# Two-layer message-passing kernel: 125-row transfers cut into 112 and 13 rows, and one group of on-chip tiles placed 64 bytes later

### Which function is being tuned?

```python
def layer0(node_feat, edge_feat, src, dst, ...):      # edge_feat: 20625 x 256
    e = relu(edge_feat @ We1 + be1) @ We2 + be2       # 256 -> 512 -> 256
    msg = relu(node_feat[src] + e)
    out_h = segment_sum(msg, dst, num_segments=625)
    return relu(((1 + eps) * node_feat + out_h) @ Wn1 + bn1) @ Wn2 + bn2

def layer1(x, src, dst, edge_attr, ...):              # edge_attr: 20625 x 64
    ei = concatenate([x[src], edge_attr], axis=-1)
    core = relu(ei @ W1 + b1) @ W2 + b2
    gate = sigmoid(ei @ Wg + bg)
    agg = segment_sum(gate * core, dst, num_segments=625)
    return layernorm(agg + x) * gamma + beta

x = layernorm(x + layer0(x, edge_attr_256, src, dst, ...))
x = layernorm(x + layer1(x, src, dst, edge_attr_64, ...))
```

### What was edited?

Each transfer of 125 rows is issued as two, one of the first 112 rows and one of the other 13: the load of `xn`, the store of `xtab`, the five stores of `ptab` and the five of `out`. The semaphores' targets grow accordingly. All are still issued by SyncE, except the 13-row parts of `out`, which GpSimd issues behind its last gather, and the 13-row part of the fifth tile of `ptab`, which ScalarE issues. In on-chip memory a filler of 64 bytes per partition is put ahead of `xg`, and the filler behind `onehot` is made 64 bytes smaller, so that `xg`, `mf_gate` (with `mf` and `gate`), `rf`, `low` and `onehot` begin 64 bytes later and everything behind them stays.

```diff
+ROW_PARTS = (slice(0, NP // 16 * 16), slice(NP // 16 * 16, NP))
...
         xl = sb("xl", [P, 2, KD, BLK], F32R)
+        sb("between", [P, 16])
         xg = sb("xg", [P, 2, TPB, 2 * D])
         mf_gate = sb("mf_gate", [P, 2, 2, TPB, D])
...
         onehot = sb("onehot", [P, 2, TPB, WIN], BF16)
-        sb("apart", [P, 48])
+        sb("apart", [P, 32])
         hh = sb("hh", [P, 2, KH, BLK], F32R)
...
-            sp.dma_start(xn[:, :, :], x.rearrange("(t p) d -> p t d", p=NP)).then_inc(s_x, 16)
+            for part in ROW_PARTS:
+                sp.dma_start(xn[part, :, :], x.rearrange("(t p) d -> p t d", p=NP)[part, :, :]).then_inc(s_x, 16)
             sp.dma_start(be2b[:, :], be2.partition_broadcast(P)).then_inc(s_x, 16)

             sp.wait_ge(xb2_ready, NT)
-            sp.dma_start(xtab.rearrange("(t p) d -> p t d", p=NP), xb2[:, :, :]).then_inc(s_xtab, 16)
+            for part in ROW_PARTS:
+                sp.dma_start(xtab.rearrange("(t p) d -> p t d", p=NP)[part, :, :], xb2[part, :, :]).then_inc(s_xtab, 16)
...
                 sp.wait_ge(p_done, t + 1)
-                sp.dma_start(ptab[t * NP:(t + 1) * NP, :], pt_head[:, t, :] if t < HEAD_TILES else pt_last).then_inc(s_ptab, 16)
+                p_rows = ptab[t * NP:(t + 1) * NP, :]
+                for part in ROW_PARTS[0:2 if t < HEAD_TILES else 1]:
+                    sp.dma_start(p_rows[part, :], pt_head[part, t, :] if t < HEAD_TILES else pt_last[part, :]).then_inc(s_ptab, 16)
...
                 sp.wait_ge(res_done[g], t - FIN_GROUPS[g][0] + 1)
-                sp.dma_start(out[t * NP:(t + 1) * NP, :], yn[:, t, :]).then_inc(s_out, 16)
+                sp.dma_start(out[t * NP:(t + 1) * NP, :][ROW_PARTS[0], :], yn[ROW_PARTS[0], t, :]).then_inc(s_out, 16)
             sp.wait_ge(s_out, 16 * NT)
+            sp.wait_ge(s_out_rest, 16 * NT)
...
-            pool.wait_ge(s_xtab, 16)
+            pool.wait_ge(s_xtab, 32)
...
-            pool.wait_ge(s_ptab, 16 * NT)
+            pool.wait_ge(s_ptab, 16 * 2 * NT)
             gather(1, 0, ptab, 2 * D)
             for b in range(1, NBLK):
                 gather(1, b, ptab, 2 * D)
+            for g, t in OUT_ORDER:
+                pool.wait_ge(res_done[g], t - FIN_GROUPS[g][0] + 1)
+                pool.dma_start(out[t * NP:(t + 1) * NP, :][ROW_PARTS[1], :], yn[ROW_PARTS[1], t, :]).then_inc(s_out_rest, 16)
...
             nc.scalar.activation(table_in[:, :], ln_eps[0:1, :], ACT.Sigmoid)
+            act.wait_ge(p_done, NT)
+            act.dma_start(ptab[HEAD:NODES, :][ROW_PARTS[1], :], pt_last[ROW_PARTS[1], :]).then_inc(s_ptab, 16)
...
-            dve.wait_ge(s_x, 32)
+            dve.wait_ge(s_x, 48)
```

More of the change, by code:

```diff
@@ L206, in gnn_two_layers @@
         s_b2, s_small, s_x, s_idx, s_src, s_nodew = sem("s_b2"), sem("s_small"), sem("s_x"), sem("s_idx"), sem("s_src"), sem("s_nodew")
-        s_xtab, s_ptab, s_out = sem("s_xtab"), sem("s_ptab"), sem("s_out")
+        s_xtab, s_ptab, s_out, s_out_rest = sem("s_xtab"), sem("s_ptab"), sem("s_out"), sem("s_out_rest")
         pool_const, dve_const = sem("pool_const"), sem("dve_const")
```

### Where does the old version spend its time?

One profiled execution on the slowest core, in us unless ns is written; L12 is line 12 of the kernel. 1 busy time (PEld: TensorE's weight loads), 2 busy tenths in 40 slices (PEclk: granted clock), 3 DMA queues, 4 the chain that ended last, 5 costly groups with the idle time before them and its releaser, 6 DMA issues.

```text
span 832.1 us, 19750 instructions
## 1 busy us (share of the span) xinstructions
PE 790.1 (95%) x6908; PEld 721.9 (87%) x6908; DVE 638.2 (77%) x965; ACT 461.0 (55%) x721; POOL 503.7 (61%) x417
## 2 busy tenths in 40 slices
PE   6899999999999999999999999879999999999991
PEld 5789899989998999899988898669999999899990
DVE  5398776777677767776776666349999999999995
ACT  4377665666566566656665553225555555555541
POOL 3577766676667666766674641266777766677710
PEclk9999999999999999999999999999999999999996
DMA  4884433443444344334433222176776676666621
GB/s 155 259 233 144 129 108 111 139 120 102 124 139 117 104 126 139 113 99 135 139 117 94 62 82 75 48 205 201 212 215 201 205 211 203 192 205 214 209 59 33
DMA packets 63705, 120.16 MB, mean 144 GB/s; under 512 B 9979, under 2 KB 31589, under 8 KB 63670
## 3 DMA queue, kind: packets, MB, share of 16 engines
q0 software_dynamic: 20864, 63.89, 27.1%
q1 hardware_dynamic: 42374, 55.82, 21.3%
q10 hardware_dynamic: 432, 0.00, 0.0%
HBM read 106.50 MB, written 13.18 MB: 144 GB/s over the span
## 4 chain that ended last, share of the span: by engine, by line
PE 85%; DMA 5%; DVE 4%; issue 3%; POOL 1%; SPq 0%; ACT 0%; DVEq 0%; ACTq 0%; POOLq 0%
PE bank L598 26%; PE bank L582 13%; PE u_banks L582 12%; PE bank L790 12%; PE bank L566 6%; PE bank L758 4%; PE u_banks L777 3%; PE bank L760 2%; PE bank L762 2%; PE u_banks L778 2%; DMA xg<-ptab,src_all 2%; POOL xg L357 1%; DMA be2b<-in_be 1%; DMA xtab<-yn 1%; DMA xg<-xtab,src_all 1%
## 5 line engine op out<-in xcount | busy, mean ns | idle before, releaser
L357 POOL DMA_INDIRECT xg<-ptab,src_all x162 | 178.7, 1103 | 81.4 <-issue 41.6
L357 POOL DMA_INDIRECT xg<-xtab,src_all x162 | 177.3, 1094 | 55.5 <-issue 39.0
L598 PE MATMUL bank<-we_h,hh 128*128 128x256 f32 x648 | 182.5, 282 | 0.3 <-DVE mf_gate L943 0.3
L598 PE MATMUL bank<-we_h,hl 128*128 128x256 f32 x648 | 181.1, 280 | 0.0
L598 PE MATMUL bank<-we_l,hh 128*128 128x256 f32 x648 | 180.7, 279 | 0.0
L366 POOL TENSOR_TENSOR xl<-raw,xh 128x1024 fp32r<-128x1024 f32 (+1 forms) x40 | 94.6, 2364 | 120.7 <-ACT xh L421 120.7
L934 DVE TENSOR_TENSOR hl<-hf,hh 128x512 fp32r<-128x512 f32 (+1 forms) x164 | 115.4, 708 | 57.6 <-ACT hf L453 57.3
L459 ACT ACTIVATE mf_gate<-mf_gate 128x512 f32<-128x512 f32 x81 | 51.2, 632 | 138.8 <-DVE mf_gate L943 138.5
L598 PEld LDWEIGHTS bank<-we_h,hh 128*128 128x128 f32 x648 | 121.3, 187 | 2.8 <-issue 1.4
L598 PEld LDWEIGHTS bank<-we_l,hh 128*128 128x128 f32 x648 | 121.8, 188 | 2.0 <-issue 0.7
L598 PEld LDWEIGHTS bank<-we_h,hl 128*128 128x128 f32 x648 | 121.6, 188 | 0.0
(11 more groups left out here) (146 smaller groups left out, 2052.9 us busy)
## 6 DMA issues: line engine op xcount, KB each, us to landing
raw<-in_efT SPq DMA_DIRECT2D x40, 512.0 KB, 3.9
eparts<-ex SPq DMA_DIRECT2D x80, 128.0 KB
xh<-eparts SPq DMA_DIRECT2D x40, 256.0 KB
er<-in_eaT SPq DMA_DIRECT2D x80, 64.0 KB
xg<-xtab,src_all POOLq DMA_INDIRECT x162
xg<-ptab,src_all POOLq DMA_INDIRECT x162
wn<-in_Wn SPq DMA_DIRECT2D x2, 512.0 KB
ptab<-mf_gate SPq DMA_DIRECT2D x4, 250.0 KB
```

Of the source, the lines that this page charges most:

```text
L357: nc.gpsimd.indirect_dma_start(xg[:, q, t, 0:width], None, table, bass.IndirectOffsetOnAxis(ap=src_all[:, b * TPB + t:b * TPB + t + 1].bit ...
L598: mm = nc.tensor.matmul(bank[4 + c][:, (t % 2) * D:(t % 2 + 1) * D], v[:, q, k, t * P:(t + 1) * P], we2[w][:, k, :], start=(n == 0), stop= ...
```

### How long did it take before?

| what | value |
|---|---|
| median of 3 runs | 832.99 us (832.0 to 834.91) |
| profiled execution, its own time | 833.9 us |
| span of the profile | 832.1 us |
| mean granted TensorE clock | 0.985 of full speed |
| PE busy | 790.1 us (95% of the span) |
| DVE busy | 638.2 us (77%) |
| POOL busy | 503.7 us (61%) |
| ACT busy | 461.0 us (55%) |
| gathers from `xtab` on POOL | 162, 177.3 us busy |
| gathers from `ptab` on POOL | 162, 178.7 us busy |
| chain that ended last, by engine | PE 85%, DMA 5%, DVE 4%, issue 3%, POOL 1% |

### What was expected?

TensorE was taken to set the time from 60 to 500 us, leaving gains only at start, turn and end: 5.5 + 1.2 = 6.7 us off 833.0 gave 826.3 us, range 821.5 to 830.5.

### Faster or slower?

New time over old: 0.9912, so faster.

The changed kernel took 825.45 us (median of 6 runs, 823.29 to 827.5) against 832.65 us (median of 6, 831.72 to 834.91): ratio 0.9912, 95% interval 0.9891 to 0.9932, so 0.9% faster. The profiled spans are 824.7 and 832.1 us. TensorE does the same work in both, 790.1 us busy.

A forecast was written before the change was run, and what follows sets the result against it.

The forecast's parts named there:

- That few DMA engines share a 125-row transfer: At the start, the load of xn ends with DMA engines 0.29 busy at 97 GB/s, as if few shared it.
- xn and be2b 2 us sooner, 2 us less at TensorE's entry to layer 0: Start: spread loads land some 2 us sooner, cutting VectorE's 2.3 us wait and about 2 of TensorE's 3.4 us.
- xtab from 8.85 to 5 us: Start: store estimated at 5 us; first gathers and xl about 4 us earlier, removing TensorE waits of 2.8 and about 1 us.
- The sum of the start: Start: the gains from earlier loads and the shorter xtab store were put together at 5.5 us.
- Start kept at 5.5 us: The start's 5.5 us gain was carried in full into the kernel's total time.
- Turn, 1.2 us: Turn from layer 0 to layer 1: the last ptab store, 3.95 us on the chain, loses about 1.2 us.
- End, 0: Behind the last arithmetic: shorter stores on SyncE set against GpSimd's own issue of the small parts, net 0.
- Addresses, 0: Later tiles: new addresses could change engine or gather speed, but TensorE hides that unless its weight loads are hit; 0.
- the rival of slower weight reads: The 64 bytes slow TensorE's reads, 0.2 us in each of 82 block steps: 16 us, about 843 us; slower 0.05.

### Why was the prediction right, and which of its steps were not?

The forecast was 826.3 us with a range of 821.5 to 830.5; measured were 825.45 us. The main cause of the gain is that the transfers of the start (the load of `xn`, the store of `xtab`) are spread over the DMA engines instead of holding about a third of them busy. With these two split alone the kernel took 825.91 us against 832.77 (ratio 0.9926, interval 0.9899 to 0.9954). With only the `ptab` and `out` stores split the ratio was 0.9971 (0.9954 to 0.9989), and with only the 64 bytes it was 1.0006 (0.9988 to 1.0025). By these ratios the parts make 8.1 us together, within the interval of the whole change (5.7 to 9.1 us).

Two names are used below. The first sum is the first group of matmuls by which TensorE sums messages by destination. A stand is a time in which TensorE is idle.

- **That few DMA engines share a 125-row transfer: right.** The load of `xn` ended at a DMA share of 0.29 before. Cutting the same two transfers at row 115 instead of 112 brought shares of 0.34 and 0.22, near 5/16, and `xtab` took 7.69 us, against 8.85 us whole and 3.42 us cut at 112. The Trainium skill, page "DMA: Bandwidth & Descriptors", section "Why a DMA increments its semaphore by 16 and not by 1", states that a transfer goes to the largest number of engines, at most 16, that divides the size of the slowest dimension on both of its sides. By that rule it is 5 engines for 125 and for 115 rows and 16 for 112. The shares above agree for 5; for 16 the traces show only the shorter times.
- **xn and be2b 2 us sooner, 2 us less at TensorE's entry to layer 0: right.** They had landed by 14.0 us instead of 16.1, and TensorE began layer 0 at 17.11 us instead of 19.18.
- **xtab from 8.85 to 5 us: mis-sized, and it mattered.** It took 3.42 us. The forecast had the first gathers come about 4 us earlier, which is the shorter store alone; with the earlier loads its own numbers give 5.9 us, and measured were 7.15 us (27.64 to 20.49). TensorE's waits between its entry and the first sum fell from 4.17 us (2.79, 0.33 and 1.05) to 0.23, so by 3.94 us, against the 3.8 us (2.8 and about 1) that the forecast had counted. That needed the shorter store: GpSimd had `xl`, the low part for the next block, ready at 27.75 us, and TensorE took it up at 28.29 us. With a store of 5 us, by an estimate from these numbers, `xl` would have come 1.6 us later and TensorE would have waited about 1 us.
- **The sum of the start: added up wrongly.** Its terms, 2, 2.8 and 1 us, make 5.8 us and not 5.5.
- **The clock: left out of the sum.** From TensorE's entry to the first sum, the waits taken off, it needed 24.55 us before and 22.43 us after (28.72 - 4.17 and 22.66 - 0.23). It stood 3.36 us at the entry before and was then granted 0.69 of full speed from 18 to 22 us; after a stand of 1.47 us it kept 1.00. So the first sum came 2.07 + 3.94 + 2.12 = 8.13 us earlier, not 5.5. Before, this lower clock was hidden in the wait for `xl`: with only the 64 bytes moved, TensorE kept 1.00 after a stand of 3.63 us and then waited 4.52 us for `xl` instead of 2.79. With the store of `xtab` short that wait is gone, and a lower clock delays the first sum: with `xtab` split and `xn` whole, the stand was 3.7 us, the clock 0.53 and 0.61, the first twelve matmuls took 5.46 us instead of 2.8, and the first sum came at 44.21 us instead of 39.77.
- **Start kept at 5.5 us: wrong, half of the 8.1 us was given back.** SyncE issues ten loads for the node stage ahead of the edge features of block 4. That load was issued only at 36.5 us and took 11.74 us; ScalarE waited 4.9 us for it, TensorE then 2.38 us for the messages behind it, and after that TensorE ran at 0.50 of full speed from 54 to 56 us. The second sum came 5.62 us earlier and the end of layer 0 only 4.01 us, so 2.5 us were lost up to that sum and 1.6 us behind it, of which the lower clock from 54 to 60 us makes about 1.5. With those ten loads issued later, the wait was gone and layer 0 ended 8.24 us earlier than before.
- **Turn, 1.2 us: mis-sized.** The last `ptab` store took 2.31 to 2.33 us in three kernels with it split and 3.92 to 3.99 in five with it whole, so 1.6 us. The pair of profiles shows 3.3 us at this place. The other 1.7 us is the clock of the node matmuls, which differs between runs: with only `ptab` and `out` split, reaching this place at 522.98 us (before: 522.91), they had the full clock; with the 64 bytes alone or the node loads later they did not.
- **End, 0: wrong.** From the last square root to the end it was 9.48 to 9.98 us in five kernels with `out` whole and 8.62 to 8.93 us in three with it split. The two means, 9.76 and 8.72, give 1.0 us. GpSimd's issue of the small parts stands on the chain but did not eat the gain.
- **Addresses, 0, and the rival of slower weight reads: the 0 was right.** With the 64 bytes alone the interval allows at most 2.1 us more, where the rival had 16. The weight loads of the sums took 96 to 97 ns each before and after, and TensorE is busy 790.1 us in both.

So the total came out because the errors cancelled, and that was luck: a start that kept 4.0 us instead of 5.5 was made up by 0.4 us more at the turn and 1.0 us at the end. In this pair of profiles 1.7 us of clock went the same way and 0.9 us of layer 1 the other.

What stays open: how much of the start a run keeps. With `xn` and `xtab` split alone layer 0 ended 6.7 us earlier, in the full change 4.0, with block 4's load landing at 46.8 and 48.2 us; each is one profile, and whether that is chance or has to do with the other parts was not settled. Layer 1 took 280.8 to 286.2 us over the eight profiles, in no order that a part of the change explains, so single spans can't carry differences below some us. That the later node loads save time over the change is shown for layer 0 alone, in one profile of each; for the whole kernel the medians, 823.54 and 825.45 us, lie within overlapping intervals.

### What carries over to other kernels?

If the DMA share stands near a simple fraction (here 0.29, about 5/16) while one transfer is waited for, look at its row count: cutting the 125 rows of a 625 KB store into 112, which 16 divides, and 13 took it from 8.85 to 3.42 us, while a cut into 115 and 10 left it at 7.69 us. Price an earlier start by following it two or three steps on: what stands next in the queue can take back half of it. And look whether a wait hides a lower clock; when the wait goes, the clock begins to count.

### What did the runs show of the hardware that had not been expected?

- The length of a stand did not decide what clock TensorE was granted behind it. At the entry to layer 0, stands of 1.11, 1.29 and 1.47 us left it at 1.00, and stands of 2.86, 3.36, 3.68 and 3.79 us in four kernels were followed by 0.50 (20 to 22 us); but 3.63 us, with only the 64 bytes moved, left it at 1.00. Later, stands of 2.79 us (before) and 2.02 us (cut at row 115) ahead of the second block left it at 1.00, while one of 1.83 us at the same place (only `ptab` and `out` split) was followed by 0.50, as were 4.52 us with only the 64 bytes and 2.38 us ahead of the second sum after the change.
- The node matmuls, the same instructions behind nearly the same history, ran at the full clock in some runs and not in others: 0.89 and 1.74 us, or 1.53 and 2.77 us.
- With the target 64 bytes later, GpSimd took 1048, 1053 and 1062 ns for a gather from `ptab` in three kernels, and 1083 to 1103 ns in the five others. The gathers from `xtab` stayed at 1093 to 1103 ns in all eight.
